# Moving the key projection, its high part and its low part forward within each step of the second attention

### What does this kernel compute?

```python
# x: (16, 512, 128) after the first layer; 16 heads of 64 in the second attention
xn = _layernorm(x, axis=-1)
q = jnp.einsum('ntc,hdc->nhtd', xn, w_q)
k = jnp.einsum('ntc,hdc->nhtd', xn, w_k)
v = jnp.einsum('ntc,hdc->nhtd', xn, w_v)
a = jnp.einsum('nhtd,nhsd->nhts', q, k) / jnp.sqrt(jnp.asarray(dk, x.dtype))
mask = jnp.arange(t)[:, None] < jnp.arange(t)[None, :]
a = jnp.where(mask[None, None], jnp.asarray(-jnp.inf, a.dtype), a)
a = jax.nn.softmax(a, axis=-1)
y = jnp.einsum('nhts,nhsd->nthd', a, v)
y = y.reshape(y.shape[0], y.shape[1], -1)
s = y @ w_o
...
```

### What does the change do?

In each of the 125 steps that project, TensorE computes k's projection directly behind q's, ahead of the third score round and the last block of maxima. ScalarE copies k's high part directly behind q's, ahead of the third exponential. VectorE takes k's low part directly behind q's, ahead of the last maxima and their split into two parts. The instructions themselves, their number and their shapes stay the same; the wait on `mT_in` moves with the projection.

```diff
                     exp(s, 1)
                     if s.project:
                         high(s.r + 3, i3, 0)
+                        high(s.r + 3, i3, 1)
                     exp(s, 2)
-                    if s.project:
-                        high(s.r + 3, i3, 1)
                     if s.values:
...
                         maxima(s.r + 2, q % 2, 1)
                     if s.project:
                         low(s.r + 3, i3, 0)
+                        low(s.r + 3, i3, 1)
                     if s.max:
                         maxima(s.r + 2, q % 2, 2)
                         m_split(s.r + 2, q % 2)
-                    if s.project:
-                        low(s.r + 3, i3, 1)
                     if s.over:
                         o_over_sums(s.g - 2, s.at)
...
                         project((q + 3) % PB, 0)
+                        mT_in.wait(pe, r + 1)
+                        project((q + 3) % PB, 1)
                     score_round(s, 2)
                     maximum(2)
-                    if s.project:
-                        mT_in.wait(pe, r + 1)
-                        project((q + 3) % PB, 1)
                     if s.values:
```

### Where does the old version spend its time?

One profiled execution on the slowest core, in us unless ns is written; L12 is line 12 of the kernel. 1 busy time (PEld: TensorE's weight loads), 2 busy tenths in 40 slices (PEclk: granted clock), 3 DMA queues, 4 the chain that ended last, 5 costly groups with the idle time before them and its releaser, 6 DMA issues. The chain is left out here.

```text
span 3294.6 us, 63646 instructions
## 1 busy us (share of the span) xinstructions
PE 2804.1 (85%) x20037; PEld 1750.0 (53%) x20037; DVE 2378.4 (72%) x5517; ACT 1626.2 (49%) x2647; POOL 1649.9 (50%) x1635
## 2 busy tenths in 40 slices
PE   0036489999999995999999999999999988999998
PEld 0024233333333334666666666666666656887877
DVE  8978548887888875666666666666666656888887
ACT  3444425554555552554454445445444535555554
POOL 4536512212212212555555555555555555888887
PEclk9987669999999996999999999999999998999999
DMA  2000022223223220111111110111011013223232
GB/s 51 0 7 0 10 88 98 77 78 102 75 79 102 74 59 20 35 32 36 36 33 30 37 37 27 37 36 33 31 37 37 27 58 114 92 89 96 82 99 64
DMA packets 174483, 177.37 MB, mean 54 GB/s; under 512 B 33840, under 2 KB 126065, under 8 KB 174322
## 3 DMA queue, kind: packets, MB, share of 16 engines
q1 hardware_dynamic: 174336, 175.47, 17.1%
HBM read 121.77 MB, written 43.12 MB: 50 GB/s over the span
## 5 line engine op out<-in xcount | busy, mean ns | idle before, releaser
L1705 DVE CUSTOM_DVE_ANT_0 a_scored<-a_pMax,a_causal 128x128 bf16<-128x128 f32 (+3 forms) x1024 | 450.0, 485 | 452.3 <-PE a_pMax L1873 452.3
L1010 DVE TENSOR_REDUCE a_max<-a_pair_banks 128x2 f32<-128x1024 f32 (+3 forms) x512 | 406.5, 821 | 167.4 <-PE a_pair_banks L624 97.1
L1618 ACT ACTIVATE a_PT<-a_pST 128x1024 f32<-128x1024 f32 (+1 forms) x384 | 339.0, 883 | 347.9 <-PE a_pST L1863 335.2
L1567 POOL TENSOR_SCALAR_AFFINE_SELECT a_PT<-a_PT 128x256 f32<-128x256 f32 x512 | 203.4, 410 | 600.5 <-ACT a_PT L1618 570.0
L944 ACT ACTIVATE a_PT<-a_pair_banks 128x1024 f32<-128x1024 f32 (+1 forms) x384 | 336.6, 883 | 333.7 <-PE a_pair_banks L624 192.3
L2130 POOL TENSOR_TENSOR m_silu<-m_silu,m_cw 128x512 f32<-128x512 f32 x256 | 400.5, 1589 | 130.0 <-ACT m_silu L2168 130.0
L2208 DVE TENSOR_TENSOR m_hT_low<-m_hT,m_hT_high 128x512 fp32r<-128x512 f32 x256 | 278.6, 1088 | 77.8 <-ACT m_hT_high L2155 77.7
L1881 PE MATMUL a_pO<-a_PT,a_V 128*64 128x512 f32 (+3 forms) x2048 | 303.9, 439 | 1.2 <-POOL a_PT L1567 1.2
L878 POOL TENSOR_TENSOR a_att<-a_att,a_rows 128x512 f32<-128x512 f32 x16 | 20.2, 1266 | 564.4 <-DVE a_att L1074 564.4
L2168 ACT ACTIVATE m_silu<-m_pG 128x512 f32<-128x512 f32 x256 | 153.0, 599 | 209.8 <-PE m_pG L2248 199.7
L1585 POOL TENSOR_TENSOR a_SM<-a_PT 128x768 f32<-128x768 f32 x128 | 235.0, 1836 | 10.6
(11 more groups left out here) (296 smaller groups left out, 7118.6 us busy)
## 6 DMA issues: line engine op xcount, KB each, us to landing
a_rden<-inverse_sums_dram SPq DMA_DIRECT2D x256, 128.0 KB, 2.8
m_cw<-cw_dram SPq DMA_DIRECT2D x32, 1024.0 KB, 5.5
a_KS<-k_parts_dram SPq DMA_DIRECT2D x64, 224.0 KB
a_QS<-q_parts_dram SPq DMA_DIRECT2D x64, 192.0 KB
a_xn_staged<-xn SPq DMA_DIRECT2D x32, 256.0 KB, 3.0
a_max_rows<-a_mT SPq DMA_DIRECT2D x512, 2.0 KB
q_parts_dram<-a_parts SPq DMA_DIRECT2D x16, 384.0 KB, 2.6
k_parts_dram<-a_parts SPq DMA_DIRECT2D x16, 384.0 KB
```

The source lines that it names most:

```text
L1010: last = v.tensor_reduce(MX[:, :, p, j], max_bank[m][:, :, at:at + (j + 1) * P], AX.X, ALU.max, negate=True)
L1567: g.affine_select(out=blocks, in_=blocks, compare_op=ALU.is_ge, fill=0.0, base=0, pattern=[[0, 2], [1, P]], channel_multiplier=-1).then_in ...
L1618: a.activation(PT[s.q % 2][:, :, k * TOK:k * TOK + w], pST[:, :, 0:w], ACT.Exp, scale=SCALE).then_inc(exped.sem, 1)
L1705: last = v.tensor_tensor_reduce(scored[:, cc, at:at + w], pMax[:, cc, at:at + w], causal[:, TOK - w:], -1.0, 3e38, ALU.add, ALU.min, MX[pa ...
```

### How fast was the old version?

| | |
|---|---|
| time, median of 3 runs (lowest to highest) | 3303.62 us (3297.83 to 3314.3) |
| span of the profiled execution | 3294.6 us |
| TensorE matmul busy (PE) | 2804.1 us, 85% |
| VectorE busy (DVE) | 2378.4 us, 72% |
| ScalarE busy (ACT) | 1626.2 us, 49% |
| GpSimd busy (POOL) | 1649.9 us, 50% |
| from 2000 to 2300 us, inside the second attention: PE, DVE, ACT, POOL busy | 291.65, 197.87, 150.50, 169.08 us |

### What was predicted before the run?

The prediction took the loop through VectorE and the row-maxima transfers, not TensorE, to set the pair's length; 64 pairs times 0.75 us is 48 us, so 3255 us, 8 times in 10 between 3215 and 3305.

### Did it help?

Faster: a run takes 1.7% less time than it did.

The changed kernel takes 3253.39 us (median of 4 runs, 3245.58 to 3254.05), the kernel before on the same chip 3308.49 us: ratio 0.9827, 95% interval 0.9804 to 0.985. It is about 55 us faster. The profiled execution has a span of 3251.7 us as against 3294.6 us, 42.9 us less; the one of the kernel before is its quickest of four (3297.83 us), so the spans show less than the medians.

A forecast was written before the change was run, and what follows sets the result against it.

The forecast's parts named there:

- The mechanism: VectorE's split finds the memory port free, its division starts ahead of GpSimd's next sum or just behind a short mask.
- A full TensorE that was not the limit: TensorE looks full but waits 0.55 us for row maxima in each of 36 step pairs; the VectorE loop sets pair length.
- The two meetings with GpSimd: VectorE's split and division, both read as held by GpSimd at the memory port: to save some 0.5 us, end 1.35 sooner.
- The sum of terms: Whole attention stage: 64 pairs times 0.75 us is 48 us, giving 3255 us.
- the term of 0.75: Saving per step pair in us, with division ending 1.35 us sooner but the reciprocal perhaps held by a pushed-back GpSimd sum.
- TensorE's own term: q's last matmul to v's first: 2.20 us to 1.8, so 0.4 in each of two steps.
- The prediction's way to the slower side: Port order does not turn; later third exponential and last maxima hold up TensorE 0.3 us a pair: 3323 us; slower: 0.06.

### Why was the prediction right, and where it missed?

The prediction was 3255 us and the time was 3253.39 us, 0.9827 of the time before (0.9804 to 0.985). The saving was forecast at 48 us, from a kernel that then stood at 3303.62 us by three runs, and measured at 55 us, from 3308.49 us by four. The mechanism was the one forecast. That the times lie within 2 us is in part luck: two terms were mis-sized and others were missing, as told below.

**The main cause.** VectorE's division of the attention outputs (128x1024, both inputs in SBUF) used to start 0.04 us behind a GpSimd sum of 1.29 us and was held until that sum ended: median 2336 ns. In the changed kernel it comes before that sum, held only by the end of a short GpSimd mask: median 1310 ns. In the loop through VectorE and the transfers, the reciprocal starts 6.80 us after the even step's second maxima (2005.70 to 2012.50) instead of 7.85 us (2004.46 to 2012.31). SyncE issues the transfers of the row maxima behind those of the inverted sums, and it does so 4.2 us after the reciprocal's start in both kernels. The first two lines are of the kernel before, the third of the changed one:

```profile
2004.46 0.69 DVE L1705 CUSTOM_DVE_ANT_0 a_scored<-a_pMax,a_causal 128x512 bf16<-128x512 f32 x1 [3.62 <-PE a_pMax L1873]
...
2016.52 2.53 SPq L1492 DMA_DIRECT2D a_max_rows<-a_mT  x4
```

```profile
2016.72 2.54 SPq L1492 DMA_DIRECT2D a_max_rows<-a_mT  x4
```

So the row maxima come sooner by the same 1.05 us, and the period of a pair of steps falls from 21.8 to 20.7 us in two pairs of four and by 0.8 and 1.05 us in the others. Two runs show that this is the cause. With VectorE's order alone put back, the division took 2332 ns again and the kernel 3311.89 us (1.0015 of before, 0.9997 to 1.0032), though TensorE and ScalarE kept their new order. With nothing of the change, but with GpSimd's sum made to wait for the division, the division took 1216 ns and the kernel 3264.83 us (0.9884, 0.9849 to 0.9919).

**A full TensorE that was not the limit: right.** The prediction said that TensorE, busy 292 of 300 us, waits for row maxima in every pair and that the loop through VectorE and the transfers sets the period. With VectorE's order put back, the denser TensorE order only raised that wait from 19.9 / 36 = 0.55 to 34.3 / 36 = 0.95 us a pair.

**The two meetings with GpSimd: right on the division, not borne out on the split.** The prediction read two VectorE instructions as held by GpSimd, the split of the row maxima (128x8) and the division, and put both into its saving. The split did fall from 0.70 to 0.17 us, as predicted. But no run shows a worth of its own: with VectorE's order put back it took only 0.27 us and nothing was gained, since the division still stood behind the sum; with the kernel before and the sum made to wait for the division, it took 0.70 us and most was gained. In the changed kernel it helps the division to come in time: k's low part is taken in the time of the hold, and the division starts before the sum. The Trainium skill, "SBUF — State Buffer", section "Who interferes with whom", says that a VectorE instruction with two SBUF inputs contends with a GpSimd instruction that reads SBUF, and that one with a single SBUF input outside the two-port modes does not. The traces agree on the first: the division was held. For the second, k's low part (one input in PSUM, one in SBUF) had a median of 692 ns in both kernels, in the changed one with a GpSimd sum beside it in 125 of 128 cases. The split has a single input, in SBUF, and was held all the same; in which mode it ran, no trace here shows.

**The sum of terms: near in total, its term mis-sized.** The prediction counted 0.75 us a pair although it had the division end 1.35 us sooner, because it feared that the reciprocal would be held by the delayed GpSimd sum. It was not: the reciprocal takes 0.25 us with a sum running beside it (2012.10 to 2012.83). After the second maxima the division starts 0.33 us sooner (3.88 us behind them instead of 4.21) and is 1.03 us shorter. The loop shortened by 1.05 us in three pairs of four; the other 0.3 us went where VectorE now waits for TensorE (0.22 us) instead of following the division at once. 64 pairs at 1.05 us would be 67 us, and the stage saved 51.1 us. Two parts of the difference can be named. The 15 pairs with work for the next batch element gained only about 0.8 us (22.88 to 22.09 us), and three pairs lost 1.6 us each to a lower TensorE clock. Together that is 9 us; the other 7 us are missing mostly in the first and last pairs of the stage, whose gains were smaller, and were not traced further. So the term of 0.75 was 0.3 too low and the losses were missing, and the errors nearly cancel.

Why those 15 pairs gained less can be read from the timeline, though no run tests it. Their odd step has one more VectorE subtraction with both inputs in SBUF, x's low part, between division and reciprocal. Once, at 1270.25 us in the changed kernel and with no GpSimd instruction beside it, it took 0.69 us. Here it is before and after:

```profile
2054.41 1.21 DVE L1692 TENSOR_TENSOR a_xT_low<-a_xT,a_xT_high 128x512 fp32r<-128x512 f32 x1
```

```profile
2031.88 1.42 DVE L1691 TENSOR_TENSOR a_xT_low<-a_xT,a_xT_high 128x512 fp32r<-128x512 f32 x1 [0.28 <-ACT a_xT_high L1605]
```

Before, it ran beside GpSimd's third sum. In the changed kernel VectorE first waits 0.28 us for ScalarE, and then it meets the second sum, which the division pushed back (2030.61 to 2032.75). From the second maxima to the reciprocal this loop takes 8.18 us instead of 8.95, only 0.77 us less, and these are the pairs in which TensorE still waits 0.9 us for the row maxima.

**TensorE's own term: right for the stretch, too high for the pair.** The prediction estimated 0.4 us in each of two steps, from q's last matmul to the work behind k's projection; measured are 1.81 us instead of 2.20 in the even step and instead of 2.19 in the odd one. But little of that reaches the pair. Two runs that differ only in TensorE's and ScalarE's order, both with GpSimd's sum made to wait for the division, have periods of 20.97 and 20.72 us, so it is worth 0.25 us a pair (8.6 us by medians whose intervals overlap) and not 0.8. Where the rest goes was not traced. The total did not suffer, as the division's order alone brought the pair from 21.8 to 20.97 us, more than the 0.55 us of listed waiting.

**The prediction's way to the slower side did not come.** It feared that the third exponential and the last maxima, which come later, would hold up TensorE. The last maxima start 2.67 us behind the second ones instead of 1.95, but from 1700 to 2500 us the changed kernel lists no wait of TensorE but the one for the row maxima.

What stays open: how much the split's own hold is worth was not sized apart; where half of TensorE's shorter stretch goes is not known; and why the clock fell in just three pairs of the changed kernel was not tried.

### What carries over to other kernels?

When an instruction takes nearly twice its usual time and always ends the same time after another engine's instruction (here 1.1 us), look at who came first: here coming 0.04 us too late cost about 1 us in nearly every pair of steps. An engine at 97% busy need not be the limit; a short wait that returns in every period names the loop that is, and work saved elsewhere turns into more of that wait. If two engines meet at a port, put the instruction that lies on the loop first, by an order or a semaphore, rather than leave it to chance. Then look at what the other engine's pushed-back instruction meets next: here, by the timeline, one more VectorE instruction of the same loop in one pair of four.

### What did the runs show of the hardware?

A TensorE wait can cost more than its length. With the division forced behind two GpSimd sums, TensorE waited 1.93 us a pair on average, behind that wait the granted clock fell from 1.00 to 0.50 (2.4 to 1.2 GHz) in six pairs of eight, and a stretch of work of 2.38 us took 3.76 us: 1.4 us on top of the wait, and 3430.52 us in all. The same happened three times in the changed kernel, near 1787, 2128 and 2469 us, each time behind a step that works for the next batch element. One of them, by stretch:

```profile
1787.00:1789.00 2.00, 2.00 (x9) 0.80 (x9) 0.90 (x5) 1.18 (x2) 0.40 (x1) 0.52 0.00 0
...
1790.50:1793.00 2.50, 2.50 (x24) 1.14 (x22) 0.00 (x0) 0.80 (x2) 0.00 (x0) 1.00 0.00 0
```

It followed this wait for the row maxima:

```profile
1786.79 0.58 PE L1861 MATMUL a_pST<-a_max_rows,a_ones_rows 64*128 64x512 f32 x2 [0.92 <-DMA a_max_rows<-a_mT]
```

Not every wait of that size did so. The changed kernel has 14 waits of 0.86 to 0.92 us for the row maxima, and the clock fell behind three of them. With VectorE's order put back, TensorE waited 0.95 us on average in each of 36 pairs, up to 1.2 us, and its clock stayed at 1.00 over the 800 us around them.

A reciprocal over 128x16 floats in SBUF was not held by GpSimd: it took 0.24 to 0.26 us in every pair of all six traces, in 46 pairs of the changed kernel with a GpSimd sum beside it. An integer operation over 128x8 was held (0.70 us).
